# Local attention of layer 2: the products of q, k and v spread over four units instead of two

**Profiler page.** One profiled execution on the slowest core, in us unless ns is written; L12 is line 12 of the kernel. 1 busy time (PEld: TensorE's weight loads), 2 busy tenths in 40 slices (PEclk: granted clock), 3 DMA queues, 4 the chain that ended last, 5 costly groups with the idle time before them and its releaser, 6 DMA issues. The chain is left out here.

```text
span 8803.5 us, 153538 instructions
## 1 busy us (share of the span) xinstructions
PE 7819.7 (89%) x53946; PEld 5546.0 (63%) x53946; DVE 6584.6 (75%) x13236; ACT 5613.6 (64%) x10019; POOL 1519.1 (17%) x1289
## 2 busy tenths in 40 slices
PE   7888887999997888888889998688888888889998
PEld 6777666666674444444467776466666666666667
DVE  8999998777557999999954445777765666676777
ACT  7888887888346877777834443355553555527886
POOL 0000000000220000000001111244431434310002
PEclk9999998999998999999989999899999999999999
DMA  1000000000000222222220000000000000000000
GB/s 50 0 0 0 0 0 1 0 0 0 0 0 26 79 79 82 79 79 79 84 75 0 0 0 16 0 0 0 0 0 5 0 0 0 0 0 1 0 0 20
DMA packets 54723, 166.53 MB, mean 19 GB/s; under 512 B 7666, under 2 KB 31936, under 8 KB 37824
## 3 DMA queue, kind: packets, MB, share of 16 engines
q1 hardware_dynamic: 54592, 164.79, 5.2%
HBM read 156.36 MB, written 8.42 MB: 19 GB/s over the span
## 5 line engine op out<-in xcount | busy, mean ns | idle before, releaser
L965 ACT ACTIVATE l1f_hT<-l1f_pH,l1f_b 128x512 f32<-128x512 f32 x512 | 351.8, 687 | 543.0 <-PE l1f_pH L902 534.7
L469 DVE TENSOR_TENSOR_SCAN l0a_state<-l0a_decay,l0a_drive 128x1024 f32<-128x1024 f32 x256 | 584.4, 2283 | 40.5 <-ACT l0a_decay L697 40.5
L2686 POOL TENSOR_TENSOR l2t_inv<-l2t_n,minus_half 128x16 f32<-128x16 f32 x128 | 419.9, 3280 | 1032.9 <-DVE l2t_n L2585 1032.7
L1965 PEld LDWEIGHTS l1a_p<-l1a_prod,ident 128*128 128x128 f32 x4096 | 480.9, 196 | 166.7 <-DVE l1a_prod L1840 117.4
L1965 PE MATMUL l1a_p<-l1a_prod,ident 128*128 128x128 f32 x4096 | 498.6, 282 | 78.4 <-DVE l1a_prod L1840 74.0
L582 PE MATMUL l0a_pY<-l0a_prod,ident 128*128 128x256 f32 x2048 | 537.1, 410 | 0.1
L688 ACT ACTIVATE l0a_dta<-l0a_dt,l0a_a_floor,l0a_a_half 128x255 f32<-128x255 f32 x1024 | 528.0, 589 | 0.8
L910 PEld LDWEIGHTS l1f_pY<-shared,l1f_hT 128*128 128x128 f32 x4096 | 472.7, 192 | 39.2 <-issue 39.2
L831 DVE SCALAR_TENSOR_TENSOR l1f_r<-l1f_pY,l1f_gates,l1f_r 128x128 f32<-128x128 f32 x512 | 144.2, 344 | 450.8 <-PE l1f_pY L910 450.8
L910 PE MATMUL l1f_pY<-shared,l1f_hT 128*128 128x128 f32 x4096 | 476.7, 275 | 0.0
L902 PE MATMUL l1f_pH<-l1f_xT,shared 128*128 128x512 f32 x1024 | 460.7, 596 | 0.0
(11 more groups left out here) (493 smaller groups left out, 20486.7 us busy)
## 6 DMA issues: line engine op xcount, KB each, us to landing
l1a_window<-val_rows SPq DMA_DIRECT2D x128, 1024.0 KB, 4.6
val_rows<-l1a_val SPq DMA_DIRECT2D x32, 128.0 KB, 1.9
shared<-L_ffn_W SPq DMA_DIRECT2D x1, 2048.0 KB, 8.0
out<-rows SPq DMA_DIRECT2D x1, 2048.0 KB, 8.7
out<-rows SPq DMA_DIRECT2D x1, 1280.0 KB, 6.0
l0a_w_conv<-L_attn_conv_w SPq DMA_DIRECT2D x1, 1024.0 KB, 5.4
l0a_pick<-bc_pick SPq DMA_DIRECT2D x1, 1024.0 KB, 7.5
shared<-L_ffn_w SPq DMA_DIRECT2D x1, 1024.0 KB, 7.0
```

Of the source, the lines that this page charges most:

```text
L469: chain.link(eng.tensor_tensor_scan(out=state[k][:, :, :].rearrange("p g s -> p (g s)"), data0=decay[k][:, :, :].rearrange("p g s -> p (g ...
L965: eng.activation(hT[e % 2][:, c, :], pH[k % 4][:, :], ACT.Gelu, bias=b1[:, k:k + 1] if has_bias else 0.0).then_inc(h_ready, 1)
L1965: ins = eng.matmul(p4[:, t * P:(t + 1) * P], core.ident[:, :], prod[k][:, j, :], start=(k == 0 and j == 0), stop=(k == 1 and j == RUN - 1))
L2686: eng.tensor_tensor(inv[t][:, :], n2[t][:, :], core.minus_half[:, 0:2 * H], ALU.pow).then_inc(inv_ready, 1)
```

**Old kernel.**

| what | value |
|---|---|
| time, median of 3 runs | 8801.11 us (8798.95 to 8804.32) |
| time of the profiled execution, its span | 8805.56 us, 8803.5 us |
| PE, DVE, ACT, POOL busy, whole span | 89%, 75%, 64%, 17% |
| local attention, depth 0, 5690 to 6580 us (890 us): PE, DVE, ACT, POOL busy | 778.79, 631.52, 492.29, 409.14 us |
| local attention, depth 1, 6805 to 7690 us (885 us): PE, DVE, ACT, POOL busy | 774.70, 596.60, 491.51, 357.65 us |

**Task.**

```python
h = shift_token(x)
qkv = h @ wqkv                                  # 128 -> 3 * 512
q, k, v = jnp.split(qkv, 3, axis=-1)            # 8 heads of 64
q = l2norm(q) * qs
k = l2norm(k) * ksc
q, k = rotary_xpos(q, k)
o = local_attention(q, k, v)                    # windows of 64: each row sees its own and the one before
x = x + o.transpose(0, 2, 1, 3).reshape(b, n, INNER) @ wo
```

**Modification.** The fills keep their order and their two banks. Before, the first unit of a lane had q, k and v of tile 0 and the second those of tile 1. After, the first has q and k of tile 0, the second v of tile 0 and q of tile 1, the third k of tile 1 and the fourth v of tile 1, on PE and on ACT alike. What DVE, POOL and the other steps do, and in which unit, stays.

```diff
+        FILLS_AT = ((0, 1), (2, 3), (4,), (5,))
...
-                def project(i, lane, t):
-                    qk, vals = fills_of(t)
-                    if t == 0:
-
-                        eng.wait_ge(S.xT_ready, S.nth(i, lane))
-                    for f, a in qk:
+                def project(i, lane, fills):
+                    for f in fills:
+                        t, part = f // 3, f % 3
+                        if f == 0:
+
+                            eng.wait_ge(S.xT_ready, S.nth(i, lane))
                         at, which = fill(i, lane, f)
                         if not isinstance(at, int) or at >= 2:
                             eng.wait_ge(fill_copied, at - 1)
                         eng.matmul(pQ[:, which, :], S.xT[lane][:, t * P:(t + 1) * P],
-                                   wqkv[:, a * L2_INNER:(a + 1) * L2_INNER], start=True, stop=True).then_inc(fill_in_psum, 1)
...
+                                   wqkv[:, part * L2_INNER:(part + 1) * L2_INNER], start=True, stop=True)\
+                           .then_inc(fill_in_psum, 1)
...
-                        if u % HALF_U < 2 and (lane == 1 or more):
-                            project(ahead, lane, u % HALF_U)
+                        if lane == 1 or more:
+                            project(ahead, lane, FILLS_AT[u % HALF_U])
...
-                        if u % HALF_U < 2 and (lane == 1 or more):
-                            fills(ahead, lane, u % HALF_U)
+                        if lane == 1 or more:
+                            fills(ahead, lane, FILLS_AT[u % HALF_U])
```

More of the change, by code:

```diff
@@ L2860, in _ @@
                 rows(0, 0, (0, 0))
-                project(0, 0, 0)
-                project(0, 0, 1)
+                project(0, 0, range(FILLS))
                 turn_qk(0, 0, 0, [(1, 1), (2, 0)])
@@ L2877, in _, with fills @@
                 eng.wait_ge(tables_ready, 1)
-                def fills(i, lane, t):
-                    qk, vals = fills_of(t)
-                    for f, a in qk:
+                def fills(i, lane, these):
+                    for f in these:
+                        t, part = f // 3, f % 3
                         at, which = fill(i, lane, f)
                         eng.wait_ge(fill_in_psum, at + 1)
[L2884 to L2889, removed]
+                        if part < 2:
+                            eng.copy(raw[t][:, part, :], pQ[:, which, :])
+                            eng.activation(sq[t][:, part, :], pQ[:, which, :], ACT.Square).then_inc(fill_copied, 1)
+                        else:
+                            eng.copy(v[lane][:, t, :, 0:D], pQ[:, which, :].rearrange("p (h d) -> p h d", h=H))\
+                               .then_inc(fill_copied, 1)
                 def turned(lane, t, a, place):
@@ L2945, in _ @@
                 rows(0, (0, 0))
-                fills(0, 0, 0)
-                fills(0, 0, 1)
+                fills(0, 0, range(FILLS))
                 for a in range(2):
```

**Effect.** Slower: a run takes 1.7% more time than it did.

The changed kernel takes 8951.92 us (median of 4 runs, 8948.61 to 8954.38) against 8801.49 us of the kernel before (4 runs, 8798.95 to 8804.32): a ratio of 1.0173, 95% interval 1.016 to 1.0186. It is 150 us slower, outside the predicted 8790 to 8868 us. In the profiles the span went from 8803.5 to 8946.7 us, and PE's busy time, for the same products, from 7819.7 to 7859.6 us.

A forecast was written before the change was run, and what follows sets the result against it. PE, busy some 87% of the time, was taken to stand still for ACT; losses of 0.1 + 0.1 + 0.47, near 0.67 us a sequence, times 64 gave 43 us, so 8843 us; predicted 8840 us, range 8790 to 8868.

The forecast's parts named there:

- The bank wait goes: Local attention stages: the v fill's 0.32 us wait for the square of q disappears, giving back 0.64 us a sequence, 41 us.
- First unit: PE loses a 0.97 us v fill, y comes only 0.87 us sooner: the old 0.32 us and 0.1 more go to waiting.
- Second unit, the exponential: q's copy and square, then o's copy, precede the exponential: PE's 0.26 us wait becomes about 0.7, net 0.1 us longer.
- Third unit: A copy and square of k delay the q copy about 0.47 us, and the next rows and y with it.
- DVE's norm of tile 1 starts later, but has microseconds to spare: Fourth unit's v fill fits in; DVE's later norm of tile 1 still precedes its need by microseconds; no term in the sum.
- PE's work is the same: Across the whole sequence, PE's work was taken as unchanged, with no term in the sum.

**Why the prediction was wrong.**

Some words first. A sequence is worked in four units. A fill is one of the six products that make q, k and v of the next sequence; o are the outputs of the weighted sum, and y is their product with `wo`.

The prediction had the right side, slower, and 43 us for a loss of 150 us (8801.49 to 8951.92 us), which is 2.56 us a sequence (28.24 to 30.80 us) where it had 0.67. The main cause of the outcome is two things that its sum did not hold: a longer wait of TensorE for VectorE, worth 0.83 us a sequence, and a clock that falls in nearly every sequence, worth 1.11 us. With VectorE scaling o ahead of the next sequence's norm and rotation, the changed kernel takes 8849.01 us; with one useless product put where TensorE waits in the third unit, and nothing else, it takes 8893.95 us. With that order on VectorE and k of tile 1 put back into the second unit, the loss is gone (8790.82 us); but the kernel before gets to 8786.0 us by that order alone, so the spread of the fills gains nothing even then.

- **The bank wait goes: right.** The v fill's 0.32 us wait for a bank is gone from the profile; the fills wait for nothing.
- **First unit: right in kind, small.** y was to wait about 0.1 us more than the bank wait gave back, some 1.2 us in all. It waits 1.39 us for the copy of k, where it had waited 0.78 us and the v fill 0.32 us. By the starts y came 0.83 us sooner (4.25 us behind the lane's first fill in place of 5.08 us), near the 0.87 us of the forecast.
- **Second unit, the exponential: right.** The forecast was 0.7 us; the wait is 0.74 us.
- **Third unit: right in size.** The wait ahead of the next rows was to grow from 0.24 us by 0.47 to 0.71 us; it is 0.78 us. By sequences the k fill there costs 0.47 us, as forecast: sequences without a fall of the clock take 29.69 us, and 29.22 us with k of tile 1 back in the second unit.
- **"DVE's norm of tile 1 starts later, but has microseconds to spare": the step that failed first.** It looked at tile 1 alone. Norm and rotation of tile 0 stand ahead of the scaling of o in VectorE's list, and they start when ScalarE has squared k, which the change makes no earlier. TensorE, freed of a v fill and a bank wait, comes to the weighted sum of the second unit about 0.9 us sooner, and finds the outputs not yet out of its banks: it waits 0.86 us there, where the profile of the kernel before shows no wait. What the first unit gave, the second gave back: from the lane's first fill to this weighted sum it is 7.99 us in both kernels. With o scaled ahead of them, sequences without a fall of the clock took 28.60 us in place of 29.69 us, 1.09 us less. The same order took 0.26 us off the kernel before, so 0.83 us of it came with the change.
- **"PE's work is the same": the step that failed second.** The instructions are the same, their time is not. Behind the third unit the granted clock falls from 1.00 to 0.50 for some 3.4 us, in 15 of 16 sequences between 6000 and 6500 us, and each fall costs 1.11 us. Ahead of it TensorE stood still three times close together, 0.74, 0.78 and 0.83 us. With the middle wait filled with a useless product, or cut to 0.24 us by taking k out of the third unit, the falls are gone; with the wait for o filled instead, they stay. The Trainium skill, in "TensorE: Matmul & The Clock Gate", section "A second HAM failure mode: psum-queue depth-cycling", tells of a kernel whose TensorE micro-idles between groups of matmuls often enough that the clock swings between its two levels; the trace agrees, with 0.50 and 1.00.

In us a sequence the loss of 2.56 is 0.62 for what the prediction counted, 0.83 for the wait for o and 1.11 for the fall of the clock. The 0.62 is what the change costs when VectorE scales o first in both kernels and no fall comes, 28.60 against 27.98 us, and the forecast of 0.67 us was right for it: the two steps that were put at nothing made the miss. Two slips of arithmetic in the prediction move nothing: 8801 and 43 us make 8844 us, and 17.5 sequences in 500 us make 28.6 us each, where the starts lie 28.24 us apart.

What stays open: with o scaled first the clock falls in only 8 of about 17 sequences, though the three waits of the third unit are the same. So the middle wait is needed for a fall, but the waits do not settle it alone. In the changed kernel the falls begin 0.4 to 1.4 us behind the start of y in the third unit, in each sequence some 0.1 us earlier than in the one before, until a sequence has none. What makes the difference between one sequence and the next was not found.

**What to carry to other kernels.**

When an engine that bounds a stage gets ahead by taking work out of a step, follow it to each buffer that it needs next, and look at what the owner of that buffer has ahead of it in its list: a wait of zero in the profile may be a buffer that came free 0.1 us in time. Work moved into a step whose helper had slack uses the slack up, and what queues behind it then waits: one product in the third unit, with its copy and square on ScalarE, cost 0.47 us a sequence there. And where TensorE's waits are pushed together, read the granted clock in short stretches of the steady part; if it falls, the waits cost more than they show, and taking out one of them can be worth more than its length: 0.47 us for the wait and 1.11 us for the fall.

**What the runs showed of the hardware.**

- Added work made the kernel faster: with one more product a sequence, 1.02 us of TensorE's time, put into the 0.78 us in which TensorE waited for the copy of q in the third unit, the changed kernel went from 1.0173 to 1.0104 of the kernel before (8951.92 to 8893.95 us), as the clock no longer fell in the steady part.
- A product of the same size some 11 us earlier in the sequence (6230.35 us, ahead of a wait for `qT` at 6241.18 us) changed next to nothing (1.0165, 14 falls between 6000 and 6500 us). The falls depend on where TensorE stands still, and not on its mean share: at full clock it was busy 25.26 us of 29.65 in the kernel without falls and 25.34 us of 29.67 in the one with them.
- A wait can cost more than the idle time that the profile shows. The wait for o showed 0.86 us on the matmuls, but the stretch around it, from the transposes ahead of the weighted sum to the fill behind it, took 2.37 us, and 1.28 us with o scaled first: 1.09 us. In the kernel before that stretch took 1.53 us and showed no wait, and having o ready sooner was still worth 0.26 us a sequence.
